# Local attention: value products, transposed probabilities and output projection moved half a tile to a tile later

## What was changed

TensorE's order within a tile is new. The value products of tile t-1 come as packs 0 and 1 directly behind the first scores of tile t, and packs 2 and 3 directly behind the second scores; before, packs 2 and 3 of t-1 stood behind the first scores and packs 0 and 1 of t near the end of tile t. The probability transposes 2 and 3 of a tile move from its end to the middle of the next tile, and the projection to a tile later (t-2 instead of t-1). ScalarE's copies and VectorE's residual follow, VectorE rotates the queries before the second maxima, and the semaphore counts and the code behind the last tile are set to the new order. No operation is added or removed.

```diff
--- before.py
+++ after.py
@@ -1413,7 +1413,7 @@
                     sp.wait_ge(stage.q["x2_done"], GROUPS + P0 + START)
                 with sp.Fori(4, TILES // 2) as i:
                     pair(i)
-                sp.wait_ge(q["y_read"], at(LAST - 3) + START)
+                sp.wait_ge(q["y_read"], at(LAST - 4) + START)
                 for p in range(2):
                     load_group(sp, S, p, p)
                 if layer == 0:
@@ -1432,7 +1432,7 @@
                 def make_later_input(u, p, after_output=True):
                     pe.wait_ge(q["sq_done"], at(u) - 1 + START)
                     if after_output:
-                        pe.wait_ge(q["y_read"], at(u) - 3 + START)
+                        pe.wait_ge(q["y_read"], at(u) - 4 + START)
                     make_input(u, p)
 
                 def make_product(j, p, signal):
@@ -1445,7 +1445,7 @@
 
                     pe.wait_ge(q["ht_low"], at(u) + inputs + START)
                     if inputs == 1:
-                        pe.wait_ge(q["y_read"], at(u) - 2 + START)
+                        pe.wait_ge(q["y_read"], at(u) - 3 + START)
                     make_product(1, p, q["k_ready"])
 
                 def make_queries(u, p):
@@ -1462,11 +1462,15 @@
                         last = pe.transpose(pt_ps[:, bank, x * P:(x + 1) * P], qk[:, g, 2 * x:2 * x + 2, :].rearrange("p h d -> p (h d)"), S.ident[:, :])
                     last.then_inc(signal, 1)
 
-                def transpose_keys(u):
+                def transpose_keys(u, after_probs=True):
+                    if after_probs:
+                        pe.wait_ge(q["pt_done"], 4 * at(u) - 4 + 1 + START)
                     pe.wait_ge(q["k_done"], at(u) + 1 + START)
                     transpose_rows(1, 0, q["k_tr"])
 
-                def transpose_queries(u):
+                def transpose_queries(u, after_probs=True):
+                    if after_probs:
+                        pe.wait_ge(q["pt_done"], 4 * at(u) - 4 + 2 + START)
                     pe.wait_ge(q["q_sum"], at(u) + 1 + START)
                     transpose_rows(0, 1, q["q_tr"])
 
@@ -1513,38 +1517,41 @@
                 def project(t, more):
 
                     if more:
-                        pe.wait_ge(q["sq_done"], at(t) + 3 + START)
+                        pe.wait_ge(q["sq_done"], at(t) + 4 + START)
+                    pe.wait_ge(q["y_read"], at(t) + START)
                     pe.wait_ge(q["o_done"], at(t) + 1 + START)
                     for x in range(KIN):
                         last = pe.matmul(in_ps[:, 1, 0:C], o_t[:, x, :], wo[:, x, :], start=x == 0, stop=x == KIN - 1)
                     last.then_inc(q["y_ready"], 1)
 
                 def tile(t, p, more, first=True):
-                    begins = first and t == 0
+                    begins, second = first and t == 0, first and t == 1
                     scores(t, p, 0)
+                    if not begins:
+                        weigh(t - 1, 0)
+                        weigh(t - 1, 1)
+                    if more >= 2:
+                        make_queries(t + 2, p)
+                    if not begins:
+                        transpose_probs(t - 1, 2, True)
+                        transpose_probs(t - 1, 3, True)
+                    if not begins and not second:
+                        project(t - 2, more)
+                    scores(t, p, 1)
                     if not begins:
                         weigh(t - 1, 2)
                         weigh(t - 1, 3)
-                    if more >= 2:
-                        make_queries(t + 2, p)
-                    if not begins:
-                        project(t - 1, more)
-                    scores(t, p, 1)
                     transpose_probs(t, 0, more)
                     transpose_probs(t, 1, more)
                     if more:
                         make_values(t + 1, 1 - p)
                     if more == 3:
                         make_later_input(t + 3, 1 - p, not begins)
-                    weigh(t, 0)
-                    weigh(t, 1)
                     if more:
                         transpose_keys(t + 1)
                         transpose_queries(t + 1)
                     if more >= 2:
                         make_keys(t + 2, p, more - 1)
-                    transpose_probs(t, 2, more)
-                    transpose_probs(t, 3, more)
 
                 make_input(0, 0)
                 pe.wait_ge(q["ht_low"], at(1) + START)
@@ -1559,9 +1566,14 @@
                 make_later_input(2, 0, False)
                 make_keys(1, 1)
                 make_queries(1, 1)
-                transpose_keys(0)
-                transpose_queries(0)
+                transpose_keys(0, False)
+                transpose_queries(0, False)
                 tiles(pe, tile)
+                weigh(LAST, 0)
+                weigh(LAST, 1)
+                transpose_probs(LAST, 2, 0)
+                transpose_probs(LAST, 3, 0)
+                project(LAST - 1, 0)
                 weigh(LAST, 2)
                 weigh(LAST, 3)
                 project(LAST, 0)
@@ -1613,17 +1625,19 @@
                     act.activation(o_t[:, :, :].rearrange("p x n -> p (x n)"), o_ps[:, :], ACT.Copy).then_inc(q["o_done"], 1)
 
                 def tile(t, p, more, first=True):
-                    begins = first and t == 0
+                    begins, second = first and t == 0, first and t == 1
+                    if not begins and not second:
+                        copy_output(t - 2)
                     if more:
                         make_squares(t + 1)
-                    if not begins:
-                        copy_output(t - 1)
                     exponentials(t, p, 0)
                     exponentials(t, p, 1)
                     if not begins:
+                        copy_probs(t - 1, 2)
+                        copy_probs(t - 1, 3)
                         make_values(t, p)
+                    exponentials(t, p, 2)
                     copy_probs(t, 0)
-                    exponentials(t, p, 2)
                     copy_probs(t, 1)
                     if more == 3:
                         make_input(t + 3, 1 - p)
@@ -1631,8 +1645,6 @@
                     if more:
                         make_keys(t + 1, 1 - p)
                         make_queries(t + 1)
-                    copy_probs(t, 2)
-                    copy_probs(t, 3)
 
                 make_input(0, 0, False)
                 make_input(1, 1, False)
@@ -1648,6 +1660,9 @@
 
                 W.load_up(act, S, io, layer)
                 tiles(act, tile)
+                copy_output(LAST - 1)
+                copy_probs(LAST, 2)
+                copy_probs(LAST, 3)
                 copy_output(LAST)
 
             @block.vector
@@ -1712,11 +1727,13 @@
                     dve.tensor_tensor(S.x3[:, here, :], in_ps[:, 1:2, 0:C], S.x2[:, here, :], ALU.add).then_inc(q["y_read"], 1)
 
                 def tile(t, p, more, first=True):
-                    begins = first and t == 0
+                    begins, second = first and t == 0, first and t == 1
                     maxima(t, p, 0)
                     if more:
                         make_norms(t + 1)
                     normalise(t, 0)
+                    if more >= 2:
+                        rotate_queries(t + 2)
                     normalise(t, 1)
                     if layer == 0 and not begins:
 
@@ -1725,13 +1742,11 @@
                     if layer == 0 and isinstance(t, int) and t == LAST - 3:
                         dve.memset(S.x3[:, 0, :], 0.0)
                         dve.memset(S.x3[:, XS, :], 0.0)
-                    if not begins:
-                        residual(t - 1)
+                    if not begins and not second:
+                        residual(t - 2)
                     maxima(t, p, 1)
                     if more:
                         make_keys(t + 1, 1 - p)
-                    if more >= 2:
-                        rotate_queries(t + 2)
                     normalise(t, 2)
                     if more == 3:
                         make_low_input(t + 3, 1 - p)
@@ -1759,6 +1774,7 @@
                 if stage:
                     stage.modulate(dve, GROUPS - 1, 1)
                 tiles(dve, tile)
+                residual(LAST - 1)
                 residual(LAST)
 
             @block.gpsimd
```

## What the kernel has to compute

```python
def _layer(x, wqkv, qs, ksc, wo, lg, lb, w1, b1, w2, b2):
    h = shift_token(x)
    q, k, v = jnp.split(h @ wqkv, 3, axis=-1)
    q, k, v = (to_heads(q), to_heads(k), to_heads(v))
    q = l2norm(q) * qs
    k = l2norm(k) * ksc
    q, k = rotary_xpos(q, k)
    o = local_attention(q, k, v)   # each window of 128 rows sees itself and the window before
    x = x + o.transpose(0, 2, 1, 3).reshape(b, n, INNER) @ wo
    ...                            # feed-forward
for l in range(DEPTH):             # DEPTH = 2
    x = _layer(x, wqkv[l], ...)
```

## Where the time went without the edit

| | |
|---|---|
| median of 3 runs | 2700.52 us (2698.32 to 2711.17) |
| profiled execution, its own time / its span | 2706.18 us / 2704.5 us |
| TensorE matmul (PE), busy | 2493.1 us, 92% |
| VectorE (DVE), busy | 2169.6 us, 80% |
| ScalarE (ACT), busy | 1582.9 us, 59% |
| GpSimd (POOL), busy | 570.9 us, 21% |
| first and last product of local attention (L1441) start | 1253.0 us, 2442.7 us |
| two query products one tile apart, start | 1507.57 us, 1522.12 us |

### Profiler output for the unedited kernel

The page is one execution under the profiler, slowest core; times in us unless marked ns, Lnnn a source line. Parts: engine busy times, 40 slices in busy tenths (PEclk is TensorE's granted clock), DMA queues, the critical chain, the costliest instruction groups (busy, mean ns, idle before and its releaser), DMA issues. The chain is left out here.

```text
span 2704.5 us, 44774 instructions
## 1 busy us (share of the span) xinstructions
PE 2493.1 (92%) x13944; PEld 1528.7 (57%) x13944; DVE 2169.6 (80%) x4533; ACT 1582.9 (59%) x3493; POOL 570.9 (21%) x411
## 2 busy tenths in 40 slices
PE   6777999999999999997999999799989999997998
PEld 3333333333333333345777777588767777775777
DVE  5888999999999999977888888555558888884665
ACT  3543676666666766653666666544346666664342
POOL 2211011101010110116433333100033333331000
PEclk8786999999999999998999999899989999998999
DMA  3344354555544544454000000220020000001111
GB/s 130 121 127 129 99 135 115 135 130 129 127 111 111 133 120 120 110 196 142 17 18 16 20 17 18 76 75 22 1 63 10 8 10 8 10 18 42 58 58 40
DMA packets 124229, 204.41 MB, mean 76 GB/s; under 512 B 22224, under 2 KB 71440, under 8 KB 120768
## 3 DMA queue, kind: packets, MB, share of 16 engines
q1 hardware_dynamic: 111344, 169.86, 22.7%
q0 software_dynamic: 8688, 21.27, 2.8%
q10 hardware_dynamic: 4080, 11.86, 1.2%
HBM read 124.91 MB, written 54.13 MB: 66 GB/s over the span
## 5 line engine op out<-in xcount | busy, mean ns | idle before, releaser
L1101 ACT ACTIVATE probs<-st_ps 128x512 f32<-128x512 f32 (+3 forms) x640 | 338.9, 530 | 303.4 <-PE st_ps L1030 165.8
L1154 DVE SCALAR_TENSOR_TENSOR geo_x<-geo_rows,kp_t 128x512 f32<-128x512 f32 (+3 forms) x640 | 439.8, 711 | 3.7 <-ACT probs L1103 3.7
L1133 DVE TENSOR_REDUCE chunk_max<-a_ps 128x1 f32<-128x512 f32 (+3 forms) x640 | 359.0, 603 | 40.6 <-PE a_ps L1013 35.0
L1103 ACT ACTIVATE probs<-geo_x 128x512 f32<-128x512 f32 (+3 forms) x640 | 360.6, 563 | 14.2 <-DVE geo_x L1160 13.8
L1441 PE MATMUL local_in_ps<-w_local,local_ht 128*128 128x512 f32 x1152 | 321.8, 416 | 9.7 <-ACT local_sq L1582 5.5
L1601 ACT ACTIVATE local_probs<-local_s_ps,local_bias,local_inv 128x256 f32<-128x256 f32 x512 | 283.8, 567 | 15.8 <-DVE local_bias L1699 15.8
L1045 PE MATMUL o_ps<-probs,vx_first 128*33 128x512 f32 (+3 forms) x1280 | 275.3, 552 | 0.0
L1898 PE MATMUL ff_ag_ps<-ff_ht_parts,w 128*128 128x512 f32 (+1 forms) x1056 | 257.1, 402 | 17.5 <-DVE ff_gate L2007 9.2
L1045 PE MATMUL o_ps<-probs,vx_ 128*33 128x512 f32 (+3 forms) x1280 | 270.6, 545 | 0.0
L1608 ACT ACTIVATE local_pt<-local_pt_ps 128x512 f32<-128x512 f32 x256 | 145.8, 595 | 210.8 <-PE local_pt_ps L1499 210.8
L1695 DVE TENSOR_REDUCE local_top<-local_s_ps 128x4 f32<-128x1024 f32 x128 | 156.8, 1225 | 116.3 <-PE local_s_ps L1485 116.3
(11 more groups left out here) (199 smaller groups left out, 4209.5 us busy)
## 6 DMA issues: line engine op xcount, KB each, us to landing
geo_rows<-geo SPq DMA_DIRECT2D x64, 512.0 KB, 7.7
piece_lo<-in_pieces POOLq DMA_DIRECT2D x15, 768.0 KB, 5.8
weight_parts<-piece_hi SPq DMA_DIRECT2D x15, 768.0 KB, 3.4
weight_parts<-piece_lo SPq DMA_DIRECT2D x15, 768.0 KB, 6.0
raw<-out_t SPq DMA_DIRECT2D x128, 64.0 KB
shares_in<-shares SPq DMA_DIRECT2D x64, 128.0 KB, 5.0
q_first<-q_parts SPq DMA_DIRECT2D x24, 256.0 KB, 4.1
k_first<-k_parts SPq DMA_DIRECT2D x24, 256.0 KB, 6.4
```

Source lines behind the costliest of these rows:

```text
L1101: act.activation(probs[:, s % PSLOTS, 0, off:GTOK], st_ps[:, (b * NB + s) % STBANKS, off:GTOK], ACT.Exp).then_inc(q["st_used"], 1)
L1103: act.activation(probs[:, s % PSLOTS, 1, off:GTOK], geo_x[:, s % GSLOTS, off:GTOK], ACT.Exp).then_inc(q["probs_ready"], 1)
L1133: dve.reduce_max(chunk_max[:, it, c:c + 1], a_ps[:, n % ABANKS, 0:width], AX.X).then_inc(q["a_used"], 1)
L1154: ins = dve.scalar_tensor_tensor(out[:, off:GTOK], geo[:, 1, at], kp_t[:, j, ds(b, 1)].rearrange("p o -> p o"), geo[:, 0, at], ALU.add, AL ...
```

## Forecast, written ahead of the run

TensorE's in-order queue was taken to bound local attention, about 14.55 us a tile; -0.35 + 0.4 + 0.15 = +0.2 us over about 60 tiles gave +12 us, with layer ends +15 us: 2715 us, between 2695 and 2728 us.

## Measured

The edit hardly moved the run time (+0.25%).

The changed kernel takes 2709.61 us (median of 19 runs, 2702.24 to 2718.94), the kernel before, timed beside it, 2705.83 us (19 runs, 2698.32 to 2711.17). The ratio is 1.0025, with a 95% interval of 1.0013 to 1.0036: 0.25% slower, or 6.8 us of the 2700.52 us that stand ahead of the prediction. The medians alone are only 3.8 us apart; the means of the 19 runs, 2711.5 and 2704.8 us, give the ratio 1.0025 too. The change lies within 0.5%.

What follows compares the result with a forecast made beforehand.

Steps and rivals of the forecast that it cites:

- What a tile saves: In each steady tile on TensorE: 0.25 us waiting for copied probabilities and about 0.1 us of switching go, 0.35 us.
- What a tile loses: In each steady tile: new TensorE waits of 0.4 us before the key product and 0.1 to 0.2 us before the query product.
- The wait of 0.4 us for the key product: Before the key product: a 1.4 us copy and low-part chain against 0.2 + 0.85 us of TensorE work, with ScalarE later.
- The term put at nothing: In the steady tiles of about 14.55 us: beside the 0.35 us a tile taken away, nothing becomes shorter.
- The mis-sized term: At the end of each layer: the work drained there adds about 1.5 us.
- The way to the other side: In the tiles: switches and pipeline fills swallow waits, 0.1 us new waiting stays, a tile saves 0.25 us; about 2688 us.

## Looking back

### Why the prediction was about right in the time and partly wrong in its terms

The main cause of the outcome has two parts. The larger is the end of each layer: the value products, transposes and projection that moved to a later tile now stand behind the last one, and from the start of the last tile to its projection it takes 5.2 and 6.5 us longer, 11 us in all. The smaller is the tile: the move took 0.33 us of waiting and switching from it and uncovered two dependency chains that cost TensorE 0.52 us, the query product's wait for the squares (0.27 us) and the key product's wait for the low part of the inputs (0.25 us). About 9 us came back elsewhere, so that 6.8 us were left.

The two waits were tested by putting work into them. With the two probability transposes put ahead of the query product, a tile went from 14.75 to 14.455 us and the kernel from 0.25% slower to 0.32% faster than before (ratio 0.9968, 0.9953 to 0.9984). Two repeated transposes ahead of the key product, 0.21 us of TensorE work, left the start of the key product where it was. The end of a layer was tested by its order alone, which gave back 1.0 us a layer; the rest of it is read from the traces.

Point by point:

- **The time.** The forecast was 2715 us, 2695 to 2728 us, with slower by over 0.5% the likeliest case at 0.50 and within 0.5% at 0.35. It came to 2709.61 us and +0.25%. The direction and the range were right, the likeliest case was not; the forecast rise of 15 us was about twice the measured 6.8 us. That the sum came as near is partly luck: the tiles were put too high by 6 us, the ends of the layers too low by 8 us, and about 9 us that came back elsewhere were not in it.
- **What a tile saves.** Foreseen: 0.25 us for value products that no longer wait for copied probabilities, and 0.1 us at the input transposes. Measured: value products from 1.26 to 1.02 us, input transposes from 0.31 to 0.22 us, together 0.33 us. Right, but for the turn of the loop below.
- **What a tile loses.** Foreseen: 0.4 us ahead of the key product and 0.1 to 0.2 us ahead of the query product, 0.55 us. Measured: 0.25 and 0.27 us, 0.52 us. The chains and the sum were right, the shares were not. The wait of 0.4 us for the key product supposed a chain of 1.4 us and a late ScalarE. The chain took 1.32 us from the input transposes to the key product, with 0.04 to 0.06 us for each handover between engines, and ScalarE took up the input copy 0.04 us behind the transposes, so it was not late.
- **The term put at nothing: the turn of the loop.** The forecast started from a tile of 14.55 us, read from two tiles within one turn of the loop, and said that beside the 0.35 us nothing becomes shorter. Yet every second tile of the kernel before took 14.73 us, as the next turn begins there, and the changed kernel takes 14.75 us for every tile. The rise is 0.18 us against the one and 0.02 us against the other, 0.10 us on average, not 0.2 us. That halves the steady part: 24 tiles cost 2.5 and 2.1 us more in the two layers, over 60 tiles about 6 us instead of 12 us.
- **The mis-sized term: the end of a layer.** Foreseen: 1.5 us each. Measured: 5.2 and 6.5 us more from the start of the last tile to its projection. Two packs of value products, two of transposes and a projection now stand behind the last tile. ScalarE's copy of the output, placed behind all exponentials, made TensorE wait 3.43 us, and behind the wait TensorE ran at the lower clock, which took 1.6 and 2.9 us. With that copy and its projection put earlier the end of a layer took 1.0 and 2.3 us less, 1.3 us of the latter through the clock.
- **What came back.** Tiles 28 to 31 are 1.3 and 1.0 us shorter, most likely since some of their work now stands behind them. The start of layer 1 is 2.6 us shorter in the mean of four profiles with the new order (77.4 against 80.0 us; 0.6 us in the changed kernel itself), that of layer 0 unchanged. The parts behind the two last projections are 3.8 us shorter together.
- **The balance.** From the profiles: steady +4.6, ends of layers about +11, tiles 28 to 31 -2.3, start of layer 1 -2.6, behind the layers -3.8 us, together near +7 us, beside 6.8 us (3.5 to 9.7 us) from the times. It closes, but the last two terms rest on few profiles and have no shown cause, and the stretch ahead of the first local attention scatters by 9 us.
- **The way to the other side.** It was that the waits would be swallowed by switches that TensorE pays anyway, at 2688 us. They were not: the intervals grew by 0.25 and 0.27 us, more than the 0.1 us that this way allowed for both. The kernel came near that time, at 2691.98 us, only where the wait for the squares was filled with work.

The Trainium skill warns, in "Perfetto Trace Analysis", section "Identifying the Most-Contended Engine", that the busy share of matmuls is a bad measure of how close a kernel is to its limit. The trace agrees: the share was 99.90% with 0.24 us of waiting in every tile of 14.57 us, and 98.17% after, where a tile is 0.7% longer on average. The intervals between starts of neighbouring groups gave the waits, the busy time did not.

### What to carry to other kernels

When work is moved in an in-order queue, look at the place it leaves as at the place it goes to: it covered a chain through other engines, and the chain's length less what is left between is the new wait (here 0.25 and 0.27 us a tile). If the chain cannot be shortened, put other independent work there; two transposes moved by one place turned +0.25% into -0.32%. Take the length of a tile over a whole turn of the loop, and price the drain behind the last tile by the other engines' queues, not by the work alone.

### What the runs showed of the hardware

- **A turn of the loop cost TensorE time behind transposes, and none behind products.** With probability transposes last in the loop's body, the first matmul of the next turn started 0.16 us later than the same matmul inside the body (tiles of 14.73 and 14.57 us), and nothing was paid where the loop was left (14.56 us). With the key product last, it started equally (1.50 and 1.51 us behind that product's start). No run isolates why.
- **VectorE stops beside a GpSimd addition.** Two normalisations took 0.62 us alone. In the kernel before, where the addition began 0.29 us behind them, they took 1.73 us and ended 0.14 us behind it:

```profile
1531.79 1.73 DVE L1706 TENSOR_SCALAR local_probs<-local_probs,local_rden 128x256 f32<-128x256 f32 x2
...
1532.08 1.30 POOL L1774 TENSOR_TENSOR local_qk_nat<-local_rot_c,local_rot_s 128x512 f32<-128x512 f32 x1 [5.01 <-PE local_pt_ps L1462]
```

  With the addition 0.73 us ahead of them, in the changed kernel, they took 0.98 us, and with the addition 0.51 us ahead, in the kernel with two transposes repeated, 1.20 us. In these two cases they end 0.42 us behind the addition (1514.66 and 1515.08; 1506.68 and 1507.10), so a delay of GpSimd by 0.2 us moved VectorE by as much. The addition itself took 1.29 to 1.30 us in all three. The Trainium skill, in "SBUF — State Buffer", section "Who interferes with whom", calls the port pair that the two engines share an exclusive lock: a VectorE instruction in a mode that uses both of its ports, which `tensor_scalar` (a normalisation here) can enter, contends with GpSimd, and the one issued later waits for the whole of the other. These rows agree with it, though no run took the addition away.
- **The clock falls in the drain.** In the changed kernel, and in the two runs with the same order behind the last tile, TensorE waited 3.43 us there in each layer. In all six cases the granted clock then fell from 1.00 (2.4 GHz) toward 0.50 (1.2 GHz), and the groups behind the wait took 1.6 to 3.0 us longer in all. At the end of layer 1 of the changed kernel the four matmuls of a projection took 3.01 us instead of 1.89 us, and the granted clock of the stretch was 0.76. Behind a wait of 1.89 us, in the run with the other order, the projection took 3.29 and 3.15 us. In the kernel before, whose waits there are 1.22 us and less, the stretch up to the last projection ran at 1.00 in three of four cases and lost the clock in the fourth.
